# Cross-attention and a mixture of experts: three moves in TensorE's order, one copy on another engine, and the shared bias as a ninth row

**Profile.** The page is one execution under the profiler, slowest core; times in us unless marked ns, Lnnn a source line. Parts: engine busy times, 40 slices in busy tenths (PEclk is TensorE's granted clock), DMA queues, the critical chain, the costliest instruction groups (busy, mean ns, idle before and its releaser), DMA issues.

```text
span 63.3 us, 1276 instructions; the slowest of 8 cores (62.5 to 63.3 us)
## 1 busy us (share of the span) xinstructions
PE 57.6 (91%) x456; PEld 46.7 (74%) x456; DVE 27.6 (44%) x94; ACT 30.9 (49%) x82; POOL 7.8 (12%) x23
## 2 busy tenths in 40 slices
PE   3985999998799999969999999999999999999940
PEld 1223437531659779938999999999999999799930
DVE  3228804469758356740763078200882062000830
ACT  0612431123930948026688968886555555525500
POOL 5817000000000503230125000000000000000000
DMA  0594989999999999999999994000000000000002
GB/s 0 110 213 144 323 243 308 328 296 291 357 313 287 339 349 331 336 323 329 305 334 336 308 344 166 10 0 0 10 0 0 0 0 0 0 0 0 0 0 72
DMA packets 3709, 11.25 MB, mean 178 GB/s; under 512 B 428, under 2 KB 1028, under 8 KB 3704
## 3 DMA queue, kind: packets, MB, share of 16 engines
q1 hardware_dynamic: 3408, 10.97, 55.6%
q10 hardware_dynamic: 296, 0.22, 1.4%
HBM read 11.07 MB, written 0.11 MB: 177 GB/s over the span
## 4 chain that ended last, share of the span: by engine, by line
PE 75%; DVE 8%; DMA 6%; issue 3%; POOL 2%; ACT 2%; DVEq 0%; POOLq 0%
PE S_ps L410 23%; PE O_ps L428 17%; PE S_ps L286 6%; PE S_ps L428 6%; DMA X_sb<-in_x_dram 6%; PE O_ps L313 4%; PE S_ps L301 3%; PE S_ps L423 2%; PE S_ps L261 2%; PE O_ps L294 2%; PE O_ps L269 1%; ACT probs_sb L497 1%; PE S_ps L325 1%; DVE pmax_sb L584 1%; PE S_ps L448 1%
## 5 line engine op out<-in xcount | busy, mean ns | idle before, releaser
L529 ACT ACTIVATE H_sb<-S_ps,mats_sb 128x112 f32<-128x112 f32 (+1 forms) x52 | 20.2, 389 | 11.3 <-PE S_ps L410 9.3
L410 PE MATMUL S_ps<-xT_sb,w_sb 128*128 128x112 f32 (+1 forms) x104 | 22.7, 302 | 0.4 <-ACT xT_sb L511 0.4
L428 PE MATMUL O_ps<-w_sb,H_sb 128*112 128x128 f32 x96 | 17.3, 276 | 0.0
L410 PEld LDWEIGHTS S_ps<-xT_sb,w_sb 128*128 128x128 f32 x104 | 15.6, 191 | 0.6 <-ACT xT_sb L511 0.6
L428 PEld LDWEIGHTS O_ps<-w_sb,H_sb 128*112 128x112 f32 x96 | 13.4, 177 | 0.3
L638 DVE SCALAR_TENSOR_TENSOR acc_sb<-O_ps,comb_sb,acc_sb 112x128 f32<-112x128 f32 x12 | 4.2, 349 | 6.2 <-PE O_ps L428 5.8
L497 ACT ACTIVATE probs_sb<-S_ps,nbias_sb 128x500 f32<-128x500 f32 x6 | 4.0, 674 | 4.8 <-DVE nbias_sb L593 4.8
L286 PE MATMUL S_ps<-ctxT_sb,qT_sb 128*56 128x500 f32 x24 | 5.9, 597 | 0.0
L313 PEld LDWEIGHTS O_ps<-ctxN_sb,PT_sb 125*64 125x64 f32 x96 | 5.3, 137 | 0.7 <-issue 0.6
L584 DVE TENSOR_REDUCE pmax_sb<-S_ps 128x1 f32<-128x500 f32 x6 | 4.0, 674 | 3.9 <-PE S_ps L286 3.8
L313 PE MATMUL O_ps<-ctxN_sb,PT_sb 125*64 125x128 f32 x96 | 5.6, 274 | 0.0
(11 more groups left out here) (104 smaller groups left out, 53.0 us busy)
## 6 DMA issues: line engine op xcount, KB each, us to landing
w_sb<-in_w_dram SPq DMA_DIRECT2D x9, 512.0 KB, 19.0
ctxT_sb<-in_ctxT_dram SPq DMA_DIRECT2D x6, 500.0 KB, 9.6
ctxN_sb<-in_ctx_dram SPq DMA_DIRECT2D x5, 512.0 KB, 15.1
rows_sb<-in_rows_dram SPq DMA_DIRECT2D x1, 224.0 KB, 14.4
mats_sb<-in_mats_dram SPq DMA_DIRECT2D x1, 151.0 KB, 13.6
mats_sb<-in_mats_dram ACTq DMA_DIRECT2D x1, 129.0 KB, 3.8
X_sb<-in_x_dram SPq DMA_DIRECT2D x1, 112.0 KB, 3.5
out_dram<-fin_sb SPq DMA_DIRECT2D x1, 56.0 KB, 1.6
```

The lines of the kernel that those rows point to most:

```text
L410: mm(UB[n % UR][:, 0:(p1 - p0) * T2], w[:, e, m * P:(m + 1) * P], xT[:, p0 * T2:p1 * T2], start=True, stop=True)\
L428: last = mm(bank[0:T2, i * D:(i + 1) * D], h, w2, start=(m == 0), stop=(m == MC - 1))
L529: A(H[:, n % HR, 0:(p1 - p0) * T2], UB[n % UR][:, 0:(p1 - p0) * T2], ACT.Relu, bias=b1[:, b:b + 1]).then_inc(relued, 1)
```

**Old kernel.**

- measured, median of 3 (lowest, highest): 65.45 us (65.21, 67.06)
- the profiled execution, its own time: 65.08 us
- its span, slowest core (all cores): 63.3 us (62.5 to 63.3)
- granted TensorE clock, every core: 1.00
- PE busy: 57.6 us (91%), 456 matmuls
- PEld (weight loads, beside PE): 46.7 us (74%)
- ACT busy: 30.9 us (49%)
- DVE busy: 27.6 us (44%)
- POOL busy: 7.8 us (12%)
- read from HBM: 11.07 MB

**Computes.**

```python
x = x + layernorm(softmax(mask(q @ k.T * scale)) @ v @ Wo + bo, g0, beta0)
    # q = layernorm(x) @ Wq + bq, k = ctx @ Wk + bk, v = ctx @ Wv + bv
h = rmsnorm(layernorm(x)) * norm_weight
shared = relu(h @ sw1 + sb1) @ sw2 + sb2
comb = top 2 of sigmoid(h @ router_w.T), normalised, over 8 experts
routed = sum over e of comb[:, e] * (relu(h @ ew1[e] + eb1[e]) @ ew2[e] + eb2[e])
x = x + shared + routed
```

**Patch.** TensorE's order: `scores(0, 2)` goes ahead of the wait for `cq` and of `turn_ctx`; `pv(0, 1)` goes ahead of `scores(1, 2)`; `turn_x(0)` goes between the halves of `pv(1, 2)`. VectorE's copy of half of the turned chunk goes behind `shift(0)`. The copy of pair 0's `o1T` goes from ScalarE to VectorE, between the copies of `Wvo` and `bvo`. The shared bias `sb2` leaves `rows` and GpSimd's addition, and becomes the ninth row of `b2` against a row of ones in `combT`; the first take of an expert adds to `X1`.

```diff
@@ -72,7 +72,7 @@
         WvT, Wo, cols = mats2[:, 0:P], mats2[:, P:2 * P], mats2[:, 2 * P:]
         bv_c, nw_c = (cols[:, i:i + 1] for i in range(2))
         rwT, b1 = cols[:, 2:2 + NE], cols[:, 2 + NE:]
-        b2 = sb("b2_sb", [NE, D])
+        b2 = sb("b2_sb", [NX, D])
         w = sb("w_sb", [P, NX, 2 * HID])
 
         ident = sb("ident_sb", [P, P])
@@ -93,8 +93,8 @@
         Wqk = sb("Wqk_sb", [P, P + 2])
         Wk_bq = sb("Wk_bq_sb", [P, 1])
         Wvo = sb("Wvo_sb", [P, D])
-        rows = sb("rows_sb", [T2, 4 * D])
-        bo_bc, g0_bc, beta_bc, sb2_bc = (rows[:, i * D:(i + 1) * D] for i in range(4))
+        rows = sb("rows_sb", [T2, 3 * D])
+        bo_bc, g0_bc, beta_bc = (rows[:, i * D:(i + 1) * D] for i in range(3))
         bvo_bc = sb("bvo_bc_sb", [T2, D])
         a1 = sb("a1_sb", [T2, NP, D])
         xn0 = sb("xn0_sb", [T2, NP, D])
@@ -132,7 +132,7 @@
         sden = sb("sden_sb", [T2, NP])
         sinv = sb("sinv_sb", [T2, NP])
         comb = sb("comb_sb", [T2, NP, NE])
-        combT = sb("combT_sb", [NE, T])
+        combT = sb("combT_sb", [NX, T])
         H = sb("H_sb", [P, HR, T])
         acc = sb("acc_sb", [T2, NP, D])
         fin = sb("fin_sb", [T2, NP, D])
@@ -177,7 +177,7 @@
         xT_made, routed, el_made, comb_made = sem("xT_made"), sem("routed"), sem("el_made"), sem("comb_made")
         comb_turned, combT_made = sem("comb_turned"), sem("combT_made")
         upped, relued, downed, job_done = sem("upped"), sem("relued"), sem("downed"), sem("job_done")
-        acc_set, y_taken, summed, out_made = sem("acc_set"), sem("y_taken"), sem("summed"), sem("out_made")
+        ones_set, y_taken, summed, out_made = sem("ones_set"), sem("y_taken"), sem("summed"), sem("out_made")
 
         block = es.enter_context(nc.Block())
         ov = out.rearrange("(p b) i d -> p (b i) d", b=2)
@@ -244,7 +244,6 @@
                 pool.tensor_tensor(rs1[:, p:p + 1], ve1[:, p:p + 1], mneg[0:T2, 0:1], ALU.pow).then_inc(a_rstd, 1)
                 pool.wait_ge(x1_stat, p + 1)
                 pool.tensor_tensor(rs2[:, p:p + 1], ve2[:, p:p + 1], mneg[0:T2, 0:1], ALU.pow).then_inc(x1_rstd, 1)
-                pool.tensor_tensor(acc[:, p, :], X1[:, p, :], sb2_bc, ALU.add).then_inc(acc_set, 1)
 
         @block.tensor
         def _(pe):
@@ -301,19 +300,19 @@
                     last = tr(S[p][c][0:KP, i * P:(i + 1) * P], probs[:, p, k * KP:(k + 1) * KP], ident[:, :])
                 last.then_inc(p_turned, 1)
 
-            def pv(p, c):
+            def pv(p, c, i0=0, i1=KPC):
                 if (p, c) == (0, 1):
                     pe.wait_ge(nat_act, 1)
                     pe.wait_ge(nat_dve, 1)
                 else:
                     pe.wait_ge(ctxN_here[p][c], 16)
-                for i in range(KPC):
+                for i in range(i0, i1):
                     k = c * KPC + i
                     for b in range(2):
                         last = mm(OM[p][b * HALF:(b + 1) * HALF, 0:D], PT[:, p, k, b * HALF:(b + 1) * HALF],
                                   ctxN[0:KP, p, c, b, i, :], start=(c == PV_ORDER[p][0] and i == 0),
                                   stop=(c == PV_ORDER[p][-1] and i == KPC - 1))
-                if c == PV_ORDER[p][-1]:
+                if c == PV_ORDER[p][-1] and i1 == KPC:
                     last.then_inc(pv_done, 1)
 
             def turn_o(p):
@@ -363,19 +362,17 @@
             mask_scores(1, 2)
             make_cq()
             scores(0, 1)
+            scores(0, 2)
             pe.wait_ge(cq_made, 1)
             turn_ctx()
-            scores(0, 2)
             scores(1, 0)
             scores(1, 1)
             turn_probs(0, 0)
             turn_probs(0, 1)
             turn_probs(0, 2)
+            pe.wait_ge(pT_act, 1)
+            pv(0, 1)
             scores(1, 2)
-            pe.wait_ge(pT_act, 1)
-            pe.wait_ge(nat_act, 1)
-            pe.wait_ge(nat_dve, 1)
-            pv(0, 1)
             pe.wait_ge(pT_dve, 1)
             pv(0, 0)
             pe.wait_ge(pT_dve, 2)
@@ -393,8 +390,9 @@
             pe.wait_ge(pT_act, 3)
             pv(1, 1)
             pe.wait_ge(pT_act, 4)
-            pv(1, 2)
+            pv(1, 2, 0, KPC // 2)
             turn_x(0)
+            pv(1, 2, KPC // 2, KPC)
 
             def up(n):
                 e, p0, p1 = JOBS[n // MC]
@@ -501,10 +499,10 @@
                 act.wait_ge(p_turned, p * SC + c + 1)
                 copy(PT[:, p, c * KPC:(c + 1) * KPC, :].rearrange("k c t -> k (c t)"), S[p][c][0:KP, :]).then_inc(pT_act, 1)
 
-            def take_o(p):
-                act.wait_ge(o1_turned, p + 1)
-                copy(o1T[:, p * T2:(p + 1) * T2].rearrange("d (b i) -> d b i", i=SQ),
-                     S[p][0][:, 0:P].rearrange("d (b h) -> d b h", h=HALF)[:, :, 0:SQ]).then_inc(o1T_made, 1)
+            def take_o():
+                act.wait_ge(o1_turned, 2)
+                copy(o1T[:, T2:T].rearrange("d (b i) -> d b i", i=SQ),
+                     S[1][0][:, 0:P].rearrange("d (b h) -> d b h", h=HALF)[:, :, 0:SQ]).then_inc(o1T_made, 1)
 
             def take_x(p):
                 act.wait_ge(xn_turned, p + 1)
@@ -515,7 +513,6 @@
             exps(0)
             copy_pT(0, 1)
             exps(1)
-            take_o(0)
             copy_pT(1, 0)
             copy_pT(1, 1)
             copy_pT(1, 2)
@@ -528,7 +525,7 @@
                 b = e * MC + n % MC
                 A(H[:, n % HR, 0:(p1 - p0) * T2], UB[n % UR][:, 0:(p1 - p0) * T2], ACT.Relu, bias=b1[:, b:b + 1]).then_inc(relued, 1)
                 if n == 1:
-                    take_o(1)
+                    take_o()
                 if n == TURN_AT:
                     take_x(1)
                 if n == ROUTE_AT:
@@ -562,6 +559,7 @@
             V.memset(zeros[:, :], 0.0).then_inc(zeros_set, 1)
             V.memset(xn0T[:, :, :, SQ:HALF], 0.0).then_inc(gaps_set, 1)
             V.memset(mrow[:, :], 0.0).then_inc(mrow_set, 1)
+            V.memset(combT[:, :], 1.0).then_inc(ones_set, 1)
 
             dve.wait_ge(x_in, 16)
             for p in range(NP):
@@ -634,19 +632,18 @@
 
             def take_y(e, p):
                 bank, i = y_slot(e, p)
-                dve.wait_ge(acc_set, p + 1)
                 V.scalar_tensor_tensor(out=acc[:, p, :], in0=bank[0:T2, i * D:(i + 1) * D], scalar=comb[:, p, e:e + 1],
-                                       in1=acc[:, p, :], op0=ALU.mult, op1=ALU.add).then_inc(y_taken, 1)
+                                       in1=(acc if e else X1)[:, p, :], op0=ALU.mult, op1=ALU.add).then_inc(y_taken, 1)
 
             def took(n):
                 dve.wait_ge(y_taken, n)
 
             max_of(0, 0)
             max_of(0, 1)
+            max_of(0, 2)
+            shift(0)
             dve.wait_ge(nat_turned[1], 1)
             V.tensor_copy(ctxN[0:KP, 0, 1, 1, :, :].rearrange("k i d -> k (i d)"), nat_bank[1][0:KP, :]).then_inc(nat_dve, 1)
-            max_of(0, 2)
-            shift(0)
             max_of(1, 0)
             max_of(1, 1)
             copy_pT(0, 0)
@@ -659,6 +656,9 @@
             make_o1(0)
             dve.wait_ge(Wvo_mm, 1)
             V.tensor_copy(Wvo[:, :], Wvo_bank[:, 0:D]).then_inc(Wvo_made, 1)
+            dve.wait_ge(o1_turned, 1)
+            V.tensor_copy(o1T[:, 0:T2].rearrange("d (b i) -> d b i", i=SQ),
+                          S[0][0][:, 0:P].rearrange("d (b h) -> d b h", h=HALF)[:, :, 0:SQ]).then_inc(o1T_made, 1)
             dve.wait_ge(bvo_mm, 1)
             dve.wait_ge(rows_in, 16)
             V.tensor_tensor(bvo_bc[:, :], Wvo_bank[0:T2, D:2 * D], bo_bc, ALU.add).then_inc(bvo_made, 1)
@@ -697,7 +697,8 @@
 
 
             dve.wait_ge(comb_turned, 1)
-            V.tensor_copy(combT[:, :], route_bank[0:NE, 0:T]).then_inc(combT_made, 1)
+            dve.wait_ge(ones_set, 1)
+            V.tensor_copy(combT[0:NE, :], route_bank[0:NE, 0:T]).then_inc(combT_made, 1)
             dve.wait_ge(downed, SPLIT * MC)
             taken = 0
             for e in range(SPLIT):
@@ -756,8 +757,8 @@
         'mats1': np.concatenate([xa['Wq'].T, xa['Wk'].T, xa['bq'][:, None], xa['bk'][:, None]], axis=1),
         'mats2': np.concatenate([xa['Wv'].T, xa['Wo'], xa['bv'][:, None], fa['norm_weight'][:, None], fa['router_w'].T,
                                  fa['eb1'].reshape(NE * MC, P).T, fa['sb1'].reshape(MC, P).T], axis=1),
-        'rows': np.tile(np.concatenate([xa['bo'], xa['g0'], xa['beta0'], fa['sb2']]), (T2, 1)),
-        'b2': fa['eb2'],
+        'rows': np.tile(np.concatenate([xa['bo'], xa['g0'], xa['beta0']]), (T2, 1)),
+        'b2': np.concatenate([fa['eb2'], fa['sb2'][None]], axis=0),
         'w': np.concatenate([w1, w2], axis=2),
     }
     names = ['x', 'ctx', 'ctxT', 'mask', 'mats1', 'mats2', 'rows', 'b2', 'w']
```

**Outcome.** Faster: a run takes 0.59% less time than it did.

| | before | changed |
|---|---|---|
| median of 16 runs (lowest, highest) | 65.26 us (64.94, 67.06) | 65.03 us (64.51, 67.56) |
| the profiled execution, its own time | 65.08 us | 64.55 us |
| spans of its cores | 62.5 to 63.3 us | 62.2 to 62.8 us |

The ratio is 0.9941, 95% interval 0.9915 to 0.9967: faster by 0.6%, 0.39 us of 65.26, where 1.0 us was forecast. Executions over 1.5% above the fastest of their kernel are left out of the ratio (3 of 16 before, 66.63 to 67.06 us; 6 of 16 changed, 65.55 to 67.56 us), so it is not the quotient of the two medians.

What follows compares the result with a forecast made beforehand. The prediction took the front before TensorE's gapless work from 28.38 us as the bound, each saving shortening the kernel one for one: 1.14 - 0.15 = 1.0 us, so 65.45 becomes 64.45. It predicted 64.5 us, range 64.0 to 65.1.

Steps and rivals of the forecast that it cites:

- early scores of pair 0's third chunk: TensorE's front: without the turned chunk (1.07 us) before these scores, the first exponential comes about 1.03 us earlier, at 14.3 us.
- The copy of pair 0's `o1T` on VectorE: Front: leaves the queue behind pair 1's exponentials, which stay put, so the projection moves up with the product; no separate size.
- the two terms: Front, TensorE: the 0.59 us wait before the turned probabilities goes, and twelve turns take 1.47 not 2.02 us; together 1.14 us.
- the wait for ScalarE's copy of turned probabilities: Before pair 0's product, which now follows the turns at once: about 0.15 us goes back, formerly hidden by the scores.
- loads as a bound that does not bind: Pair 1's last context chunk at 26.0 us, first weights at 27.2 us, close to when wanted; nothing subtracted for them.
- the two named loads: Pair 1's last context chunk, landing at 26.0 us, and the first expert weights, landing at 27.2 us.
- The turn inside pair 1's product: Turning `x` there keeps TensorE out of the `xT` chain: it waits some 0.4 us, ends the other half while ScalarE copies.
- The ninth row is free: Shared bias: same matmuls, two GpSimd additions off the path, a fourth of `rows` not loaded (0.17 us of the queue).

**Why the forecast was right in its kind and too large.**

**The main cause.** The gain hangs on the early scores of pair 0's third chunk. They bring the exponentials forward, so that TensorE's wait of 0.59 us goes and the twelve turns of the probabilities take 1.57 and not 2.02 us. With these scores put back behind the turned chunk, and VectorE's copy of that chunk ahead of the third maximum again, the kernel took 65.23 us, ratio to the kernel before 1.0012 (0.9995 to 1.0029). Of what this brings, late loads take more than half on the way to the end: with 500 KB less to load early in the queue (pair 0's second transposed chunk left out) the changed kernel ran at a ratio of 0.9865 and not 0.9941, while the kernel before with the same load left out stayed at 0.9999.

The copy of pair 0's `o1T` on VectorE was not undone by itself, and the rows say that the gain needs it too. It ran at 21.82 us on core 7 of the changed kernel. In the kernel before it ran on ScalarE behind pair 1's exponentials, at 22.65 us, 1.97 us after the first of them. These started at 20.75 us in the changed kernel, and that puts a copy behind them at 22.7 us, by estimate 0.9 us later than on VectorE. The projection, which needs this copy, would then have started no earlier than in the kernel before, and the front would have gained next to nothing.

**Where the front gains.** The front is the time from TensorE's first score matmul to its first expert matmul. The forecast took 1.14 us off it: 0.59 us of wait, and 0.55 us on the turns. Measured on a core without load waits, the turns ended 1.12 us earlier, counted from the first score. With pair 1's last scores put back ahead of the product and the 500 KB left out, the front was 18.53 us against 19.66 us of the old order, 1.13 us. The mechanism and the sum held, the two terms less so: the turns started 0.67 us earlier and took 0.45 us less (1.57 us, not 1.47), and the two errors cancel.

**What the early product costs.** The forecast took off 0.15 us for the wait for ScalarE's copy of turned probabilities. The cost was 0.33 us, the difference of 18.86 and 18.53 us of front with the product ahead of pair 1's last scores and behind them, both with the 500 KB left out. Nearly all of it is this wait, which the timeline shows as 0.25 us of idle: the product and the scores together take 3.61 us in either order, so cutting the product in two costs nothing. This term was undersized by half, and it left 0.80 us of front, not 1.0 us (18.86 for 19.66 us).

**The step that failed: loads as a bound that does not bind.** The forecast worked out that pair 1's last context chunk would land at 26.0 us and the first weights at 27.2 us, close to when they would be wanted, and put nothing for them into the sum. It read these landings on one core of one execution. In the profiled execution of the changed kernel TensorE waited for the weights on no core. It waited 0.62 us for pair 1's last context chunk on the slowest core, which reached the experts 0.30 us behind the next; without that the latest core would have been 0.80 us earlier than before, and not 0.50 us. One core waited 0.49 us for the transposed chunk whose scores had been moved forward, one 0.26 us for pair 0's last context chunk, and on a third the turns of the probabilities had started 0.6 us late, behind the transposed chunks. These three had begun their first scores 0.3 to 1.0 us before the others and reached the experts by 27.58 us, level with a core that waited for no load (27.57 us). But the same loads can set the time in another execution: in one with pair 1's last scores put back ahead of the product, the slowest core waited 1.64 us for a transposed chunk. Making only pair 1's last context chunk and the weights earlier left the ratio at 0.9945, so relief for the two named loads was not enough. With all loads from the transposed chunks on earlier the front was 18.86 us on every core.

The mechanism is slack that was spent. The old order waited 0.59 us for the exponentials in any case, and a late transposed chunk of pair 1 hid behind that wait. In the profile before, two cores wait 0.60 and 0.66 us for such a chunk and then not for the exponentials. TensorE's timeline on one of them, core 6:

```profile
15.03 1.05 PE L286 MATMUL S_ps<-ctxT_sb,qT_sb 128*56 128x500 f32 x4 [0.60 <-DMA ctxT_sb<-in_ctxT_dram]
16.02 1.87 PE L301 MATMUL S_ps<-ident_sb,probs_sb 128*125 128x128 f32 x12
```

Its first score starts at 8.42 us, so its turns end 9.47 us behind that, exactly as on core 4, which waited for the exponentials (8.71 us, and 16.16 + 2.02 us): this late chunk cost nothing. The new order has no such wait, and wants the context chunks behind it up to 0.8 us earlier as well, so that a late chunk moves the end. The sign was there, under a wait of another name.

The loads run near what a core gets. The Trainium skill (HBM Reference, "Specifications (TRN2)") gives about 358 GB/s for each core when both cores of a memory domain stream. The slowest core of the changed kernel moved 286 to 376 GB/s in the slices from 8 to 38 us, 328 GB/s in the mean, so the trace agrees. The new order reads nearly the same bytes, 11.01 MB for 11.07 MB, and gives the loads no time back.

**The turn inside pair 1's product.** As forecast TensorE waits there, 0.47 us on a core without load waits, and ends the product while ScalarE copies; the first expert matmul starts as the product ends. It was not undone by itself, and by an estimate it gains nothing on a core without load waits. On core 7 the product started at 23.86 us. In one piece it takes 2.84 us in the kernel before, so it would have ended at 26.70 us, just when `xn` was ready, and the experts would wait for `xT` only until about 27.5 us, where they started at 27.57 us.

**The ninth row is free.** The bias as a ninth row of an existing product leaves the part from the first expert matmul to TensorE's end at 32.56 us, with and without it.

**The range** of 64.0 to 65.1 us held 65.03 us, 0.07 us below its upper end. It had room for loads that take part of the gain, but the forecast gave that part no size, so that it fell inside is in part luck.

**What to carry to other kernels.**

A wait that an early stage sheds may have been the cover of loads that came late under it. Before counting such a gain whole, read for all cores, and for every load between the moved work and the end, how long after its landing it is wanted; where that is less than the spread of landings between cores, the slowest core gives it back. A reordering that moves several things deserves a price for each: here all of them without the early product made 1.13 us of front, the early product cost 0.33 us of it, and late loads hid much of both from the clock.

**What was not expected of the hardware.**

The same load takes unequal time on the eight cores. Pair 1's last context chunk landed 15.6 to 17.7 us after its issue in one execution of the changed kernel; with the start of its issue added that is 24.7 us on one core (core 4) and 26.4 us on another (core 5). The shortest, middle and longest of the five context loads of cores 5 and 7; the longest is this chunk's:

```profile
DMA to landing us min/median/max: 13.1/15.2/17.7
```
```profile
DMA to landing us min/median/max: 12.8/14.2/16.1
```

The spread of 1.7 us is twice the 0.8 us that hung on it. On core 5 the issue of this chunk itself took 1.71 us, and its four other context issues 0.51 to 0.69 us; on core 7 none of the five took over 0.78 us. The Trainium skill (DMA: Bandwidth & Descriptors, "Why a DMA increments its semaphore by 16 and not by 1") says that a load runs on up to 16 engines which finish independently, and that its semaphore counts them all. No run here looks at single engines, so whether the last of them makes the spread stays open.
